# Column sums of a self attention: one fp32 matmul, or two fp32r matmuls over high and low parts

## What was changed

`probs` is no longer normalised in place. VectorE writes the normalised values, rounded to fp32r, to `probs_hi`, and in four further operations per head the rest (`probs` times `inv` minus `probs_hi`) to `probs_lo`. The column sum becomes two fp32r matmuls that accumulate in the same bank. `ones` is fp32r. The semaphore `normed` counts eight per head, and the exponentials wait until the low parts of the head before are made, as these still read `probs`.

```diff
-    ones = sb("ones", [P, P])
+    ones = sb("ones", [P, P], F32R)
+    probs_hi, probs_lo = sb("probs_hi", [P, T], F32R), sb("probs_lo", [P, T], F32R)
...
         def column_sums(h):
-            pe.wait_ge(normed, B * h + B)
-            pe.matmul(c_bank[:, :], ones[:, :], probs[:, :], start=True, stop=True).then_inc(col_summed, 1)
+            pe.wait_ge(normed, 2 * B * h + 2 * B)
+            pe.matmul(c_bank[:, :], ones[:, :], probs_hi[:, :], start=True, stop=False)
+            pe.matmul(c_bank[:, :], ones[:, :], probs_lo[:, :], start=False, stop=True).then_inc(col_summed, 1)
...
         def exponentials(h):
             act.wait_ge(max_ready, h + 1)
+            if type(h) is not int:
+                act.wait_ge(normed, 2 * B * h)
+            elif h > 0:
+                act.wait_ge(normed, 2 * B * h)
...
-        dve.memset(ones[:, :], 1.0)
+        dve.memset(ones[:, :].bitcast(F32), 1.0)
...
             for b in range(B):
                 tok = slice(b * S, (b + 1) * S)
-                dve.tensor_scalar(probs[:, tok], probs[:, tok], inv[:, b:b + 1], None, ALU.mult)\
+                dve.tensor_scalar(probs_hi[:, tok], probs[:, tok], inv[:, b:b + 1], None, ALU.mult)\
+                   .then_inc(normed, 1)
+            dve.wait_ge(normed, 2 * B * h + B)
+            for b in range(B):
+                tok = slice(b * S, (b + 1) * S)
+                dve.scalar_tensor_tensor(probs_lo[:, tok], probs[:, tok], inv[:, b:b + 1],
+                                         probs_hi[:, tok].bitcast(F32), ALU.mult, ALU.subtract)\
                    .then_inc(normed, 1)
```

## The computation

```python
q, k, v = (qkv[:, :, 0], qkv[:, :, 1], qkv[:, :, 2])   # each (b, s, 16, 128), then heads first
scores = jnp.einsum('bhqd,bhkd->bhqk', q, k) / jnp.sqrt(jnp.float32(D_HEAD))
probs = jax.nn.softmax(scores, axis=-1)
values = jnp.einsum('bhqk,bhkd->bhkd', probs, v)       # column sums of probs, times v
values = values.transpose(0, 2, 1, 3).reshape(b, s, N_HEADS * D_HEAD)
out = jnp.einsum('bsf,fh->bsh', values, w_o)
```

## The kernel as it stood

| What | Before |
|---|---|
| time, median of 3 runs | 1747.45 us (1745.46 to 1749.23) |
| profiled execution: its own time, its span | 1741.61 us, 1739.3 us |
| PE busy | 1633.4 us (94%) |
| DVE busy | 1094.4 us (63%) |
| ACT busy | 817.5 us (47%) |
| POOL busy | 358.8 us (21%) |
| column sum matmuls (two instructions for each of 16 heads) | x32, median 592 ns each, first at 1223.6 us, last at 1497.8 us |
| normalisations (four for each head) | x64, median 279 ns, longest 940 ns |

### Its profile

The page is one execution under the profiler, slowest core; times in us unless marked ns, Lnnn a source line. Parts: engine busy times, 40 slices in busy tenths (PEclk is TensorE's granted clock), DMA queues, the critical chain, the costliest instruction groups (busy, mean ns, idle before and its releaser), DMA issues. The chain is left out here.

```text
span 1739.3 us, 27421 instructions
## 1 busy us (share of the span) xinstructions
PE 1633.4 (94%) x9463; PEld 1362.1 (78%) x9474; DVE 1094.4 (63%) x1587; ACT 817.5 (47%) x1618; POOL 358.8 (21%) x182
## 2 busy tenths in 40 slices
PE   6998999998999989999899998998999999996988
PEld 5886899887989878988799995787788888784433
DVE  5226666666666687666776761347757676447887
ACT  2224444453444555566566563235555565323453
POOL 2305300026000071000200001344434443241000
PEclk9999999999999999999999999999999999998999
DMA  8523222222222131111111112342535444221443
GB/s 320 191 72 134 72 76 88 77 74 96 84 84 72 48 115 52 56 60 48 43 66 60 54 43 67 133 145 100 178 148 203 156 164 162 73 96 61 145 121 121
DMA packets 58596, 180.91 MB, mean 104 GB/s; under 512 B 6464, under 2 KB 7616, under 8 KB 57792
## 3 DMA queue, kind: packets, MB, share of 16 engines
q1 hardware_dynamic: 58560, 180.45, 29.8%
HBM read 161.55 MB, written 18.87 MB: 104 GB/s over the span
## 5 line engine op out<-in xcount | busy, mean ns | idle before, releaser
L66 PE MATMUL bank<-xa_kn,xa_pt_hi 128*128 128x256 f32 x1024 | 293.0, 286 | 14.4 <-DVE xa_pt_lo L854 13.4
L67 PE MATMUL bank<-xa_kn,xa_pt_hi 128*128 128x256 f32 x1024 | 291.7, 285 | 0.0
L68 PE MATMUL bank<-xa_kn,xa_pt_lo 128*128 128x256 f32 x1024 | 291.6, 285 | 0.0
L854 DVE TENSOR_TENSOR xa_pt_lo<-bank,xa_pt_hi 128x512 fp32r<-128x512 f32 x256 | 170.6, 687 | 132.0 <-ACT xa_pt_hi L749 132.0
L794 ACT ACTIVATE xa_probs<-bank,xa_neg_max 128x512 f32<-128x512 f32 x256 | 172.6, 687 | 119.7 <-DVE xa_neg_max L868 119.7
L749 ACT CAST xa_pt_hi<-bank 128x512 fp32r<-128x512 f32 x256 | 143.9, 588 | 177.4 <-PE bank L662 177.4
L66 PE MATMUL bank<-xa_kt_hi,xa_qs_hi 128*128 128x512 f32 x512 | 220.3, 430 | 7.2 <-DVE xa_kt_lo L840 3.6
L849 DVE TENSOR_REDUCE xa_cmax<-bank 128x1 f32<-128x512 f32 x256 | 176.2, 690 | 69.6 <-PE bank L68 57.0
L66 PEld LDWEIGHTS bank<-xa_kn,xa_pt_hi 128*128 128x128 f32 x1024 | 198.3, 194 | 19.3 <-DVE xa_pt_lo L854 9.5
L68 PE MATMUL bank<-xa_kt_hi,xa_qs_lo 128*128 128x512 f32 x512 | 203.5, 398 | 0.0
L67 PE MATMUL bank<-xa_kt_lo,xa_qs_hi 128*128 128x512 f32 x512 | 202.6, 396 | 0.0
(11 more groups left out here) (159 smaller groups left out, 3021.2 us busy)
## 6 DMA issues: line engine op xcount, KB each, us to landing
xa_w_tile<-in_ffn SPq DMA_DIRECT2D x96, 512.0 KB, 3.2
sa_w<-in_wqkv SPq DMA_DIRECT2D x48, 512.0 KB, 5.0
sa_f_raw<-in_ffn SPq DMA_DIRECT2D x32, 512.0 KB, 4.3
ml_w<-ffn SPq DMA_DIRECT2D x64, 256.0 KB, 2.7
qp_wlat<-in_wlat SPq DMA_DIRECT2D x16, 576.0 KB, 5.7
qp_wq<-in_wq SPq DMA_DIRECT2D x16, 512.0 KB, 4.8
rope_kv<-in_ctx SPq DMA_DIRECT2D x4, 2048.0 KB, 8.1
ffn<-xa_rounded SPq DMA_DIRECT2D x32, 256.0 KB, 2.0
```

The source lines that it names most:

```text
L66: pe.matmul(out, w_hi, m_hi, start=first, stop=False)
L67: pe.matmul(out, w_hi, m_lo, start=False, stop=False)
L68: return pe.matmul(out, w_lo, m_hi, start=False, stop=last)
L854: dve.tensor_tensor(pt_lo[:, rows, :], t_bank[c % 2][:, :].rearrange("p (t s) -> p t s", s=S), pt_hi[:, rows, :].bitcast(F32), ALU.subtrac ...
```

## A guess before measuring

The prediction took TensorE as the limit in the self attention's loop over 16 heads. 1747.45 - 6.4 (column sum) + 0.3 (late VectorE) = 1741.3 us, with 1738.3 to 1745.3 holding it 8 times in 10.

## Timing with the edit

The edit cost 1.0% of the run time.

The changed kernel took 1762.65 us (median of 4 runs, 1757.75 to 1770.94) against 1746.45 us (4 runs, 1741.67 to 1749.23: the three of the table of before and one more) for the kernel before: ratio 1.010, 95% interval 1.0051 to 1.015. It is 16.2 us slower. The profiled execution took 1757.75 us, with a span of 1755.4 us against 1739.3 us.

What follows compares the result with a forecast made beforehand.

Steps and rivals of the forecast that it cites:

- What TensorE saves: Column sum in each of 16 heads: two fp32r matmuls take 0.46 us instead of 0.86, 0.40 us less per head, 6.4 us in all.
- What the new operations cost VectorE: Four more VectorE operations in each self attention head: estimated at 1.2 us, up to 2 us.
- the new wait of the exponentials is free: Exponentials of each head: they wait for low parts made a head earlier, so this should cost nothing.
- Both gaps hold the addition, so nearly none of it should reach TensorE: Between normalised values and column sum: gaps of 3.75 us mid-stage and 1.73 us at the last head hold VectorE's new work.
- GpSimd can stretch a VectorE operation: Normalisation in the self attention heads: four operations take 0.87 us undisturbed and 1.53 us beside GpSimd's work.
- The idle 7 us of VectorE in 20: Self attention, 1320 to 1340 us: VectorE is busy 12.91 us, so some 7 us of 20 are idle for the addition.
- The strongest way to the other side: Column sum: low parts 0.8 us late in every head, blocked behind GpSimd, add 6.4 us, 1753.9 us; chance of slower 0.05.
- a small price of it in the sum, 0.3 us: Self attention stage: an allowance of 0.3 us in all for single heads in which VectorE is late.

## Review

### Why the prediction was wrong

The forecast was 1741.3 us, 6 us less than the 1747.45 us from which it started; 1762.65 us were measured, 16.2 us more than the kernel before in the same comparison (1746.45 us). **The main cause:** the four new VectorE operations of each head, 1.14 us together, push VectorE's next work, the first rounding of MLP weights, into GpSimd's 2.4 us subtraction for the low parts of the projection weights. The rounding's first `scalar_tensor_tensor` is held and takes 3.4 us and not 1.2. The multiplication of v by the column sums, which frees the bank for the next v projection, comes so late that TensorE idles up to 1.2 us in each of 13 heads, 15.3 us in all. (GpSimd also holds the scaling of the row maxima by 1.8 us in these heads; its share is open, as said at the end of this part.) With all of the change kept and only ScalarE's cast of the next head's first weights moved behind its copy of the column sums, so that GpSimd works behind the values, this wait fell to 0.3 us in all and the kernel took 1740.71 us.

- **What TensorE saves: right.** Forecast was that the fp32 matmul's 0.86 us would become 0.46 us, 6.4 us in all. With the collision taken away heads stood 17.85 us apart against 18.26 us before.
- **What the new operations cost VectorE: right as a size** (1.2 us forecast, 1.14 us measured). That the new wait of the exponentials is free was right too: in the middle of the stage ScalarE starts them right behind the scaled maxima (1318.84 us, the scaling having ended at 1318.72).
- **"Both gaps hold the addition, so nearly none of it should reach TensorE": this step failed.** It looked only at the gap between normalisation and column sum. In the middle of the stage that gap did hold. What failed lay behind it: VectorE's next work is the rounding and then the values, and the v projection waits for these. It had seen that GpSimd can stretch a VectorE operation (1.53 us against 0.87), but gave no such stretch to the operations behind the new ones. Two heads of the kernel before show what room there was:

```profile
1309.98 2.35 DVE L1468 TENSOR_SCALAR sa_neg_max<-sa_neg_max 128x4 f32<-128x4 f32 x1
...
1316.37 2.73 POOL L1280 TENSOR_TENSOR sa_w_lo<-sa_w,sa_w_hi 128x1024 fp32r<-128x1024 f32 x1 [4.07 <-ACT sa_w_hi L1364]
1316.89 3.29 DVE L1190 SCALAR_TENSOR_TENSOR sa_f_out<-sa_f_lift,sa_f_scaled 128x1024 bf16<-128x1024 f32 x1
...
1320.10 0.68 DVE L1461 TENSOR_TENSOR heads<-bank,sa_cs 128x512 f32 x1
...
1333.79 1.22 DVE L1190 SCALAR_TENSOR_TENSOR sa_f_out<-sa_f_lift,sa_f_scaled 128x1024 bf16<-128x1024 f32 x1
...
1334.72 2.54 POOL L1280 TENSOR_TENSOR sa_w_lo<-sa_w,sa_w_hi 128x1024 fp32r<-128x1024 f32 x1 [3.49 <-ACT sa_w_hi L1364]
...
1337.54 0.69 DVE L1461 TENSOR_TENSOR heads<-bank,sa_cs 128x512 f32 x1 [2.53 <-ACT sa_cs L1387]
```

- **The clean head had room for the addition, but not for a hold.** With its column sum at 1335.65 us it had its values at 1338.23 (1337.54 + 0.69) and needed them at 1335.65 + 0.86 + 12 x 0.229 = 1339.26: 1.0 us of slack. Ahead of the values VectorE idled another 2.53 us, waiting for ScalarE's copy of the column sums; 10 of the 16 heads idled 2.2 to 2.9 us there. That makes 3.56 us, less the 0.40 us by which TensorE's own saving draws the need nearer. By these rows (an estimate) 1.14 us fits, but it moves the rounding's last operation from 1333.79 to 1334.93 us, behind GpSimd's start at 1334.72, and 1.14 us plus a hold of 2.2 us does not fit.
- **The head with its column sum at 1317.31 us had no room at all.** GpSimd had held VectorE twice there. Its values were there at 1320.78 us and needed at 1320.92: 0.14 us.
- **The idle 7 us of VectorE in 20 were no measure of the room.** They are a mean over both kinds of head. The 2.53 us were among them; in the held head nothing was idle ahead of the values.
- **The strongest way to the other side, low parts "blocked behind GpSimd", had the right mechanism** but at the wrong wait, the column sum, and with a small price of it in the sum, 0.3 us. Only the first head waited there. Its low parts took 3.22 us and not 1.14, as GpSimd's operation of 1223.46 us fell into them, and TensorE idled 3.4 us. In the timeline of the changed kernel:

```profile
1223.12 3.22 DVE L1487 SCALAR_TENSOR_TENSOR sa_probs_lo<-sa_probs,sa_inv,sa_probs_hi 128x128 fp32r<-128x128 f32 x4
1223.46 2.47 POOL L1281 TENSOR_TENSOR sa_w_lo<-sa_w,sa_w_hi 128x1024 fp32r<-128x1024 f32 x1 [3.16 <-ACT sa_w_hi L1366]
...
1226.40 0.79 PE L1321 MATMUL bank<-sa_probs_hi,sa_ones 128*128 128x512 f32 x1 [3.43 <-DVE sa_probs_lo L1487]
```

Where the time went: the first head's scores came 2.6 us later than before (1237.72 against 1235.11 us). From there to the last column sum the distance grew by 12.9 us (275.2 against 262.3), and behind the stage next to nothing was lost: from the last column sum to the end of the span it was 242.5 us against 241.9. A head in the middle took 19.29 us from its column sum to the next (1324.12 to 1343.41), 1.03 us more than the 18.26 us before. By the rows: TensorE resumed at 1328.68 where it could have started v at 1324.12 + 0.46 + 2.75 = 1327.33, so 1.35 us were lost and 0.40 saved, 0.95 us; the other 0.08 us is the first matmul behind the wait, 0.31 us ahead of the next one where 0.23 is usual.

Other reasons were tried. The two matmuls alone, with no low parts made, took 1741.23 us, so they are not the cost (though in that profile collisions with GpSimd left nothing of TensorE's saving in the stage: 274.0 us against 273.7). VectorE's new work alone, with the fp32 matmul kept, took 1760.79 us, the whole loss. With GpSimd's operation cut to 64 of 1024 columns and all of the change kept the kernel took 1736.71 us. So neither the added 1.14 us nor the matmuls do it without GpSimd.

One thing stays open. Each head of the changed kernel's middle meets GpSimd three times: on the scaling of the maxima (1.76 us), on the first rounding (2.2 us) and on the second rounding, behind the values, where nothing waits for it. Both runs that cured the wait took away the first two together, and how much each holds was not separated. By the rows of the changed head with its column sum at 1324.12 us they belong together (an estimate): had the scaling not been held for 1.76 us, the first rounding's two `scalar_tensor_tensor` would have started at 1321.52 (1323.28 - 1.76) and 1322.78 us, both ahead of GpSimd's operation of 1323.19, and neither would have started behind it. That the state keeps itself up was only argued: in the longer head GpSimd's third subtraction follows directly on TensorE (ScalarE's cast waited for TensorE, "3.39 <-PE"), and so meets the maxima, while in undisturbed heads of before that cast waited for its weights from DRAM and GpSimd came behind the scaling.

### What to carry to other kernels

When work is added to an engine, follow its queue to the next thing that the limiting engine needs from it, not only to the direct consumer of the new result; take the slack from the worst head, not from a clean one or from a mean. If VectorE and GpSimd both work in a stage, an operation put in front of another moves that one in time, and if it then starts behind a GpSimd operation it can be held until that one ends: here 1.14 us of new work brought a hold of 2.2 us with it. The cure can be a reordering on a third engine that decides when GpSimd starts.

### What the runs showed of the hardware

- A VectorE operation on four elements per partition was held like a big one: 1.93 us where 0.17 us is usual, until GpSimd's subtraction ended. The 128x1024 operation that started 0.09 us behind GpSimd was held some 2.2 us. What counted was the moment and not the size.
- Where VectorE started first, GpSimd's operation was the longer one: 2.73 us in the head of before whose rounding had begun at 1315.63 us, against 2.41 undisturbed.
- A wait of 3.43 us cost more than itself. Behind it TensorE's granted clock was 0.50 (1.2 GHz) where it had been 1.00 (2.4 GHz); the windows of the changed kernel around the first head's wait:

```profile
1219.00:1223.00 4.00, 3.97 (x18) 2.92 (x16) 2.31 (x6) 2.54 (x10) 1.31 (x1) 1.00 0.81 269
1223.00:1227.00 4.00, 0.60 (x2) 0.51 (x3) 3.93 (x7) 0.39 (x1) 2.47 (x1) 0.75 0.01 5
1227.00:1229.00 2.00, 2.00 (x6) 1.61 (x5) 1.97 (x2) 1.35 (x2) 0.00 (x0) 0.50 0.00 0
1229.00:1231.00 2.00, 2.00 (x6) 1.51 (x6) 1.71 (x3) 1.32 (x2) 0.00 (x0) 0.50 0.00 0
```

The waits of 1.2 us in later heads left it at 1.00, and so did the wait of 2.0 us in the kernel before. The fp32 matmul of 512 columns takes 0.86 us of TensorE and the fp32r one 0.23 us, so two fp32r passes over high and low parts do cost about half, once nothing else stands in the way.
